# Context tiles loaded singly, the K weight in four row pieces, and the first K projections run chunk by chunk

## The edit

Context tiles are loaded one per transfer, each with a semaphore of its own. The K weight is loaded, rounded and split in four pieces of 128 rows; all four low parts are made by VectorE, and the low part of the first half of Q by GpSimd. The first four K jobs, each with its own bank, run together. For the tokens of tiles 0 and 1 and then for those of tiles 2 and 3, TensorE takes weight chunk after chunk, and for each chunk the three products of all four jobs, with 256 columns. The last chunk of the second half is done job by job. The token transposes follow after all four jobs. The token loads are issued after the biases of K and Q, and the broadcast biases and the route scale later than before. The Q weight's first half goes where pieces 0 and 1 were. The dummy matmuls are 14 rather than 34. All numbers of `TIMES`, and which engine moves which transposed probabilities, are new.

```diff
-HALVES = (("k", 0), ("k", 1), ("q", 0), ("q", 1), ("v", 0), ("v", 1), ("o", 0), ("o", 1))
+HALVES = (("k", 0), ("k", 1), ("k", 2), ("k", 3), ("q", 0), ("q", 1), ("v", 0), ("v", 1), ("o", 0), ("o", 1))
 RAW_HALF = 2
-SPLIT_BY_DVE = (2, 3, 4, 6, 7)
+SPLIT_BY_DVE = (0, 1, 2, 3, 5, 6, 8)
...
-STARTUP_JOBS = (("tc", 0), ("tc", 1), ("tc", 2), ("tc", 3), ("k", 0, 0), ("k", 1, 0), ("tx", 0), ("tx", 1), ("k", 2, 0),
-                ("tx", 2), ("tx", 3), ("k", 3, 0), ("tc", 4), ("tc", 5), ("q", 0, 0), ("tc", 6), ("tc", 7), ("q", 1, 0))
+STARTUP_JOBS = (("tc", 0), ("tc", 1), ("tc", 2), ("tc", 3), ("k", 0, 0), ("k", 1, 0), ("k", 2, 0), ("k", 3, 0), ("tx", 0),
+                ("tx", 1), ("tx", 2), ("tx", 3), ("tc", 4), ("tc", 5), ("q", 0, 0), ("tc", 6), ("tc", 7), ("q", 1, 0))
+STARTUP_BANKS = (0, 1, 2, 3, 4, 0, 1, 7, 2, 3, 4, 0, 1, 2, 3, 4, 0, 1)
+FIRST_STEPS = (("job", "tc", 0), ("job", "tc", 1), ("first", 0, 0), ("first", 0, 1), ("job", "tc", 2), ("first", 0, 2),
+               ("job", "tc", 3), ("first", 0, 3), ("first", 1, 0), ("first", 1, 1), ("first", 1, 2),
+               ("job", "k", 0, 0), ("job", "k", 1, 0), ("job", "k", 2, 0), ("job", "k", 3, 0))
...
-WARM = {("job", "tc", 0): 7, ("job", "tc", 2): 9, ("begin", "k", 0, 0, 0): 7, ("job", "tx", 1): 2, ("job", "tx", 3): 5, ("begin", "q", 0, 0, 0): 4}
+WARM = {("job", "tc", 0): 7, ("job", "tc", 1): 1, ("first", 0, 0): 6}
...
-                def load_c(pair):
-                    blk, first = divmod(2 * pair, TB)
-                    sp.dma_start(c_in[blk][:, first:first + 2, :],
-                                 ctx_in[0, 2 * pair * P:2 * (pair + 1) * P, :].rearrange("(t p) d -> p t d", p=P)
-                                 ).then_inc(got_c[pair], 16)
+                def load_k_piece(c):
+                    sp.dma_start(raw_of("k", c), weight_in["k"][c * P:(c + 1) * P, :]).then_inc(got_k[c], 16)
...
+                def load_c(t):
+                    sp.dma_start(c_in[t // TB][:, t % TB, :], ctx_in[0, t * P:(t + 1) * P, :]).then_inc(got_c[t], 16)
...
                 load_c(0)
-                load_raw_weight("k", 0)
                 load_c(1)
-                load_raw_weight("k", 1)
-                load_x(0)
-                load_x(1)
+                load_k_piece(0)
+                load_k_piece(1)
+                load_c(2)
+                load_k_piece(2)
+                load_c(3)
+                load_k_piece(3)
                 load_bias("k", bk)
                 load_bias("q", bq)
...
+                    elif kind == "load_x":
+                        load_x(args[0])
+                    elif kind == "load_sel":
+                        sp.dma_start(sel_raw[:], sel).then_inc(got_sel, 16)
                     elif kind == "load_rest":
-                        sp.dma_start(sel_raw[:], sel).then_inc(got_sel, 16)
...
+                def first_products(g, half, c):
+
+                    tokens = slice(half * 2 * P, half * 2 * P + 2 * P)
+                    for m, (a, s) in enumerate(PRODUCTS):
+                        last = pe.matmul(job_bank(("k", g, 0))[:, tokens], w["k"][a][:, c, g * P:g * P + P],
+                                         c_t[s][:, 2 * half:2 * half + 2, c], start=(c == 0 and m == 0),
+                                         stop=(c == C - 1 and m == 2), skip_group_check=True)
+                    return last
...
+                    if kind == "first":
+                        half, c = args
+                        if c == 0:
+                            pe.wait_ge(job_free, nth("evac", "tc", 2 * half + 1))
+                        if half == 0:
+                            wait_weight_lo(pe, weight_number("k", c))
+                        for g in range(GROUPS):
+                            last = first_products(g, half, c)
+                    elif kind == "job" and args[0] == "k" and args[2] == 0:
+                        first_products(args[1], 1, C - 1).then_inc(job_full, 1)
+                    elif kind in ("job", "begin"):
```

More of the change, by code:

```diff
@@ L57 @@
 VALUES_ON_FOUR = 32
-WARM = {("job", "tc", 0): 7, ("job", "tc", 2): 9, ("begin", "k", 0, 0, 0): 7, ("job", "tx", 1): 2, ("job", "tx", 3): 5, ("begin", "q", 0, 0, 0): 4}
+WARM = {("job", "tc", 0): 7, ("job", "tc", 1): 1, ("first", 0, 0): 6}
 PV_TILES = ((0, 1, 2, 3, 4), (3, 4, 5, 6, 7))
 LN_ORDER = tuple(range(NT))
-MOVED_BY_ACT = tuple(c == "1" for c in "00100111010010000011110011111100101101000101011011110010111101010010011110101101011111111111111111000001100111100101110010010111")
+MOVED_BY_ACT = tuple(c == "1" for c in "10000111110111010100010011111001110100010111011101110111001101010110111011110111010111111110000111101100010000010010011101111111")
@@ L63 @@
 TIMES = {
-        "job": (460, 504, 1040, 1084, 1314, 1408, 1503, 1597, 1691, 1785, 1880, 1972, 2049, 2143, 2237, 2332, 2496,
[5 rows of a table removed]
[L70 to L87, removed]
[5 rows of a table removed]
-        "mask": (4026, 4060, 4094, 4128, 4297, 4344, 4392, 4440, 4616, 4663, 4711, 4758, 5247, 5295, 5342, 5390,
[8 rows of a table removed]
-        "exp": (4077, 4126, 4176, 4225, 4362, 4480, 4540, 4600, 4680, 4887, 4947, 5008, 5562, 5680, 5740, 5801,
[8 rows of a table removed]
@@ L111 @@
-        "invert": (4269, 4290, 4806, 4847, 4962, 5083, 5755, 5997, 6416, 6691, 7393, 7759, 7861, 8090, 8097, 8655,
[4 rows of a table removed]
-        "norm": (4294, 4340, 4385, 4430, 4831, 4887, 4944, 5000, 5056, 5112, 5168, 5225, 5781, 5837, 6255, 6311,
[8 rows of a table removed]
-        "turn": (4467, 4490, 4595, 5089, 5112, 5228, 5262, 5354, 5391, 5465, 5564, 5598, 6480, 6514, 6630, 6664,
[8 rows of a table removed]
-        "move": (4515, 4813, 4813, 5138, 5172, 5302, 5339, 5413, 5450, 5525, 5624, 5671, 6540, 6574, 6746, 6888,
[8 rows of a table removed]
-        "load_stack": (10703, 11980, 14118, 15644),
[3 rows of a table removed]
@@ L147 @@
-        "o_hi": (8221, 10192, 11053, 13345, 16203, 18860, 20530, 23532),
-        "o_lo": (8594, 10661, 12848, 13518, 16286, 19919, 23117, 23688),
-        "load_res": (13396, 22517),
-        "raw": (12508, 13441, 14073, 15934, 16922, 17047, 17172, 17561, 18259, 18418, 19010, 19281, 19671, 19796,
[4 rows of a table removed]
-        "split": (13985, 15384, 16859, 17361, 17608, 18217, 18809, 19019, 19470, 19522, 20241, 20961, 21012, 21382,
[4 rows of a table removed]
-        "split_lo": (16788, 16913, 17038, 17427, 18125, 18284, 18876, 19147, 19537, 19662, 20307, 21069, 21362,
[4 rows of a table removed]
@@ L165 @@
-        "out": (14038, 14129, 14238, 14433, 14542, 14697, 15177, 15268, 15384, 15612, 15850, 15994, 24005, 24164,
-        24255, 24687, 24778, 24870, 25097, 25188, 25279, 26164, 26255, 26799),
-        "hidden": (16942, 17064, 17149, 17217, 17520, 17588, 17656, 17724, 17976, 18044, 18112, 18409, 18780,
[8 rows of a table removed]
-        "act_hi": (17311, 17818, 18503, 19421, 20192, 21149, 21792, 22362, 23368, 23963, 25055, 26122, 26644,
-        27325, 28009, 28718, 29315, 29808, 30421, 30950, 31443, 31988, 32532, 33077, 33690, 34235, 34712, 35256,
@@ L178 @@
-        35800, 36345, 36891, 37435),
-        "act_lo": (17419, 17893, 18645, 19485, 20365, 21213, 21856, 22478, 23432, 24255, 25119, 26186, 26709,
-        27389, 28074, 28782, 29400, 29936, 30486, 31014, 31576, 32052, 32666, 33142, 33754, 34299, 34776, 35321,
-        35865, 36411, 36955, 37501),
-        "value": (17810, 17878, 18273, 18341, 18558, 18626, 18969, 19055, 19191, 19259, 19464, 19875, 19943, 20075,
[8 rows of a table removed]
-        "add": (18050, 18151, 18401, 18467, 18705, 18771, 19062, 19148, 19309, 19676, 19805, 19979, 20046, 20168,
[8 rows of a table removed]
@@ L200 @@
-        "final": (29541, 29607, 33740, 35953, 37906, 37973, 38039, 38105),
-        "res_bias": (14122, 14383, 15238, 15765, 23225, 23350, 23850, 25296),
-        "out_evac": (14355, 14897, 15501, 16111, 24373, 24987, 25525, 26916),
[6 rows of a table removed]
[L209 to L214, removed]
+        "job": (475, 590, 864, 1011, 1158, 1201, 1348, 1421, 1567, 1714, 1860, 2007, 2043, 2080, 2116, 2154, 2231,
[5 rows of a table added]
@@ new lines @@
+        "round": (552, 667, 1332, 1425, 2066, 2124, 2182, 2240, 2393, 2441, 2489, 2540, 2619, 2667, 3028, 3086,
+        3229, 3398, 3746, 4243, 4572, 5360, 7705, 8340, 8578, 8844, 9061, 9282, 9727, 10565, 12728, 13496),
+        "evac": (616, 731, 1407, 1489, 2139, 2206, 2272, 2338, 2457, 2517, 2577, 2637, 2696, 2756, 3101, 3167,
+        3293, 3471, 3819, 4381, 4645, 5451, 5654, 6054, 6364, 6778, 7264, 7778, 8413, 8644, 8908, 9125, 9346, 9812,
+        10692, 11162, 11675, 12156, 12802, 13570),
@@ new lines @@
+        "store": (2220, 2286, 2352, 2457, 3900, 4461, 4725, 5531, 9892, 10772, 12882, 13650),
+        "load_weight": (961, 2412, 2722, 4250, 9282, 9952),
+        "weight": (715, 820, 1050, 1280, 2298, 3134, 4805, 4900, 12260, 12416),
+        "weight_lo": (790, 887, 1117, 1347, 2408, 4116, 5208, 5208, 12370, 12676),
+        "load_context": (1006,),
```

(89 more changed lines are left out.)

## What the kernel has to compute

```python
def reference(x, ctx, Wq, bq, Wk, bk, Wv, bv, Wo, bo, expert_sel, keys, values, route_scale):
    # x, ctx: (8, 1024, 512); 16 heads of 32
    q, k, v = layernorm(x) @ Wq + bq, ctx @ Wk + bk, ctx @ Wv + bv
    scores = q_heads @ k_heads.T / sqrt(32)            # kept where |key - query| <= 128
    x = x + merge(softmax(scores) @ v_heads) @ Wo + bo
    y = layernorm(x)
    p = sigmoid(y @ expert_sel.T)                      # 16 experts, top 4 chosen, gates normalised
    h = relu(y @ keys[e])                              # 512 -> 128
    return x + sum_over_top4(gate[e] * (h @ values[e]))
```

## Baseline

| what | before |
|---|---|
| time, median of 3 runs | 390.31 us (390.14 to 391.37) |
| profiled execution, its own time | 389.95 us |
| span of the profiled execution, slowest core | 388.2 us |
| spans of the eight cores | 385.9 to 388.2 us |
| TensorE (PE) busy | 378.7 us, 98% |
| VectorE (DVE) busy | 284.9 us, 73% |
| ScalarE (ACT) busy | 194.3 us, 50% |
| GpSimd (POOL) busy | 180.3 us, 46% |
| TensorE's share of the chain that ended last | 91% |

### One profiled run, no edit

One profiled execution on the slowest core, in us unless ns is written; L12 is line 12 of the kernel. 1 busy time (PEld: TensorE's weight loads), 2 busy tenths in 40 slices (PEclk: granted clock), 3 DMA queues, 4 the chain that ended last, 5 costly groups with the idle time before them and its releaser, 6 DMA issues.

```text
span 388.2 us, 7052 instructions; the slowest of 8 cores (385.9 to 388.2 us)
## 1 busy us (share of the span) xinstructions
PE 378.7 (98%) x2238; PEld 298.8 (77%) x2238; DVE 284.9 (73%) x724; ACT 194.3 (50%) x487; POOL 180.3 (46%) x229
## 2 busy tenths in 40 slices
PE   6999999999999999999999999999999999999996
PEld 4888768776868787767887887888778788888884
DVE  1764887889777988979887674287859955664666
ACT  3245783578887796877546544114323332342211
POOL 3500174254553378574743749334425345553431
PEclk9899999999999999999999999999999999999999
DMA  7771436000597496662230252311514344253402
GB/s 200 199 244 64 134 127 176 1 3 3 162 206 183 117 243 159 129 135 57 81 84 30 82 157 77 94 54 27 136 54 124 95 108 108 81 137 83 135 1 108
DMA packets 38452, 42.69 MB, mean 110 GB/s; under 512 B 3328, under 2 KB 23808, under 8 KB 38416
## 3 DMA queue, kind: packets, MB, share of 16 engines
q1 hardware_dynamic: 37552, 40.68, 39.2%
q10 hardware_dynamic: 864, 1.57, 1.1%
HBM read 34.90 MB, written 6.82 MB: 107 GB/s over the span
## 4 chain that ended last, share of the span: by engine, by line
PE 91%; DVE 3%; DMA 2%; issue 2%; ACT 1%; DVEq 0%; SPq 0%; ACTq 0%
PE bank L1143 22%; PE bank L1168 20%; PE bank L1009 12%; PE bank L1066 11%; PE bank L1018 6%; PE bank L1086 5%; PE bank L1105 5%; PE bank L1031 3%; PE bank L1050 3%; DMA c_in<-ctx_dram 2%; PE bank L1000 2%; PE bank L971 1%; DVE x L947 1%; PE bank L1123 1%; PE bank L1115 1%
## 5 line engine op out<-in xcount | busy, mean ns | idle before, releaser
L669 POOL TENSOR_SCALAR probs<-probs,row_inv 128x384 f32<-128x384 f32 (+1 forms) x128 | 71.0, 570 | 87.4 <-DVE row_inv L860 87.3
L947 DVE SCALAR_TENSOR_TENSOR x<-bank,gates,x 128x512 f32<-128x512 f32 x128 | 89.7, 743 | 17.8 <-PE bank L1168 17.6
L732 ACT ACTIVATE probs<-neg_scores,neg_max 128x384 f32<-128x384 f32 (+1 forms) x128 | 74.7, 588 | 11.6 <-DVE neg_max L851 11.5
L687 POOL TENSOR_TENSOR values_lo<-raw_expert,values_hi 128x512 fp32r<-128x512 f32 x32 | 41.3, 1291 | 76.8 <-ACT values_hi L770 76.8
L851 DVE CUSTOM_DVE_ANT_0 neg_scores<-bank,window 128x384 f32<-128x384 f32 (+1 forms) x128 | 62.7, 516 | 8.8 <-PE bank L1031 4.1
L778 ACT ACTIVATE active_hi<-bank 128x512 fp32r<-128x512 f32 x32 | 19.2, 598 | 83.5 <-PE bank L1143 60.5
L1066 PE MATMUL bank<-ident,probs 128*128 128x128 f32 x352 | 52.4, 277 | 0.6 <-ACT probs_t L514 0.6
L1168 PE MATMUL bank<-values_hi,active_hi 128*128 128x512 f32 x128 | 51.4, 402 | 0.0
L1143 PE MATMUL bank<-x_t_hi,keys_hi 128*128 128x512 f32 x128 | 50.5, 394 | 0.8 <-DVE active_lo L935 0.8
L1066 PEld LDWEIGHTS bank<-ident,probs 128*128 128x128 f32 x352 | 40.6, 141 | 13.1 <-issue 3.7
L1168 PE MATMUL bank<-values_hi,active_lo 128*128 128x512 f32 x128 | 50.0, 391 | 0.0
(11 more groups left out here) (120 smaller groups left out, 658.0 us busy)
## 6 DMA issues: line engine op xcount, KB each, us to landing
raw_expert<-L_ffn_keys_dram SPq DMA_DIRECT2D x32, 256.0 KB, 3.2
raw_expert<-L_ffn_values_dram SPq DMA_DIRECT2D x32, 256.0 KB, 2.7
stack_k<-k_scratch SPq DMA_DIRECT2D x12, 320.0 KB, 7.5
stack_q<-q_scratch SPq DMA_DIRECT2D x12, 256.0 KB, 4.9
c_in<-ctx_dram SPq DMA_DIRECT2D x4, 512.0 KB, 8.5
x_in<-x_dram SPq DMA_DIRECT2D x4, 512.0 KB, 8.5
k_scratch<-k_stage SPq DMA_DIRECT2D x4, 512.0 KB, 4.5
q_scratch<-q_stage SPq DMA_DIRECT2D x4, 512.0 KB, 4.0
```

Source lines behind the costliest of these rows:

```text
L669: pool.tensor_scalar(p, p, row_inv[:, u % RING:u % RING + 1], 1.0, ALU.mult, ALU.mult).then_inc(normed, 1)
L687: pool.tensor_tensor(split_w[what][1][:, n % 2, :], raw_expert[number % NRAW][:], split_w[what][0][:, n % 2, :].bitcast(F32), ALU.subtract ...
L732: act.activation(probs[:, u % RING, lo:hi], neg_scores[:, u % NSM, lo:hi], ACT.Exp, bias=neg_max[:, u % RING:u % RING + 1], scale=-1.0, ac ...
L947: dve.scalar_tensor_tensor(out=x2[blk][:, t, :], in0=bank[value_ring(n * TB + t)][:], scalar=gates[:, blk, t, e:e + 1], in1=x2[blk][:, t, ...
```

## Forecast, written ahead of the run

TensorE was taken to bound the kernel: 6.7 us gained at the start, less 3.5 us for new waits and 0.2 us for less hidden weight loads, net 3.0 us, giving 387.3 us, between 385.2 and 390.0.

## Measured

Change in run time: -0.32%.

The changed kernel takes 389.32 us (median of 22 runs) against 390.53 us for the kernel before, measured beside it 22 times. The ratio is 0.9968, with a 95% interval of 0.9953 to 0.9983: 0.3% faster, 1.2 us. Forecast were 3.0 us and 387.3 us.

What follows compares the result with a forecast made beforehand.

Steps and rivals of the forecast that it cites:

- TensorE's lead at the start: Up to the first scores: three of eight K chunks done by 13.7 us, 4.1 us; with dummies and clock, 6.7 us ahead.
- the 0.5 us for products at full clock: First K products, which ran at a low clock before, run at full clock: 0.5 us gained.
- The sum: TensorE's own work at the start: 4.1 us of K chunks, 2.1 us of dummies, 0.5 us of clock, 6.7 us ahead.
- a matmul of 256 columns: K products: half the columns cost half the time, twelve taking 1.4 us; 0.2 us put on less hidden weight loads.
- What is given back ahead of Q: Before Q's first product: new waits for tokens, the Q weight and VectorE's four K low parts take back 3.5 us.
- The Q weight no longer held ScalarE up: Ahead of Q: its weight held ScalarE until 23.06 us; without broadcast biases ahead of it, it should land earlier; no separate size.
- Late tokens: Ahead of Q: token loads issued behind two biases put the last token transpose 2 us later relative to the work ahead.
- The dummies: Between K products at the start: dropping dummy matmuls of 1.16 us and 0.92 us, with a smaller group, saves 2.1 us.
- the low clock only as a rival: Clock stays low through K, tokens 4 us late: K up to 5 us more, 391.8 us; no chance of its own.
- From the first score on: Later stages: the net 3.0 us survives to the end; the new order counts as zero, give or take 1 us.

## Review

### Why the prediction was wrong about the size

**The outcome.** The change made the kernel 1.2 us faster (ratio 0.9968, 0.9953 to 0.9983), where 3.0 us were forecast. The main cause of the missing time is a collision of two engines that the change itself set up, and the low TensorE clock behind it. The low part of the Q weight's first half now runs on GpSimd (2.34 us) at the moment when VectorE wants to normalise the fourth token tile. VectorE's instruction takes up to 2.68 instead of 0.54 us, TensorE idles 3.4 instead of 1.3 us, and in seven of eight cores its clock falls, so that the first Q job takes up to 5.46 instead of 3.0 us. With a single wait added, so that GpSimd starts behind VectorE, all eight cores took 0.54 us and the kernel 386.1 us (0.9894 of before).

**TensorE's lead at the start: right in kind, 1 us too large.** The prediction put three of eight chunks of K ahead of 13.7 us, and the next work began at 13.35 to 13.84 us on the cores, 13.63 us on the slowest. The clock from 10 to 15 us was 1.00, as forecast, where the slowest core before had 0.66. But the other seven cores had 1.00 there before the change too, so the 0.5 us for products at full clock was to be had on one core only. The sum said TensorE's own work would be 6.7 us ahead. Counted up to the first Q product without any waits (the gap begins at 23.65 us in the median core; 0.44 us for the fourth token tile and 0.88 us for two context tiles follow), it would have stood at 25.0 us instead of 30.65: 5.7 us ahead. Two more terms were short: a matmul of 256 columns comes every 0.119 us and not every 0.114 us, 0.5 us over 96 of them where 0.2 us were put, and the transpose of the fourth context tile moved behind 13.7 us, 0.4 us. One went the other way: the 2.1 us of dummies are those of nine matmuls, and the group of two that the text names with them is worth 0.46 us more.

**What is given back ahead of Q: this step failed.** The prediction put 3.5 us on the waits for tokens, the Q weight and VectorE, and nothing on what GpSimd's new work does to VectorE. The kernel gave back 4.45 us before the first Q product (5.7 less the 1.25 us by which it started earlier). Without the collision that would have been 2.15 us, for with the wait added Q starts 3.55 us earlier than before, at 27.1 us. So the ordinary waits were overestimated, and 2.3 us of collision were not in the sum at all; the low clock then takes a further 0.7 us on the median core up to the first score (9.3 us from the first Q product against 8.6 us with the wait). The Q weight no longer held ScalarE up, as forecast: on the eight cores before, ScalarE waited 2.1 to 6.7 us for it, and on none after. The collision could be read in the kernel before, from the timeline of its slowest core and the durations (shortest, median and longest, in ns) of its four normalising instructions:

```profile
16.11 2.40 POOL L655 TENSOR_TENSOR wk_lo<-raw_weight,wk_hi 128x1024 fp32r<-128x1024 f32 x1
...
17.44 2.42 DVE L820 TENSOR_SCALAR x_in<-x_in,ln_mv,ln_rs 128x512 f32<-128x512 f32 x3
...
21.77 0.54 DVE L820 TENSOR_SCALAR x_in<-x_in,ln_mv,ln_rs 128x512 f32<-128x512 f32 x1
```

```profile
L820 DVE TENSOR_SCALAR x_in<-x_in,ln_mv,ln_rs x4: 534/542/1353, 17.4 to 21.8; 128x512 f32<-128x512 f32 x4
```

There GpSimd's low part of K stood beside the same VectorE instruction. Three of the four took 0.53 to 0.55 us; the first took 1.35 us and ended 0.28 us behind GpSimd's (17.44 + 1.35 against 16.11 + 2.40). All eight cores show it, with 1.20 to 1.37 us. On this core it cost nothing, as TensorE had K to do; on four others TensorE waited 0.3 to 1.0 us for that tile.

**Late tokens: wrong.** The tokens did come later (statistics began at 13.4 us before and at 15.7 us after, medians of the cores), but with their loads issued first again, on top of the added wait, the kernel took 386.4 us, no less than the 386.1 us without. By the order of its steps VectorE begins with the tokens when the low part of the fourth context tile is made, at 15.3 to 15.8 us in the changed kernel; on two of its eight cores it then still waited for tokens, 0.3 and 0.7 us. With the loads first the statistics began at 15.2 us, and with the wait alone at 15.3 us.

**The dummies: wrong as a pure gain.** The 2.1 us of dummy matmuls were counted as saved. Before, they stood between the token transposes and ahead of Q, where TensorE now waits, and no core's clock fell between 15 and 40 us. With 13 put into the gap ahead of the fourth token tile, and nothing else, the kernel took 387.7 us: 1.6 us faster than without, though TensorE does more. The prediction had the low clock only as a rival, from 10 to 15 us on and through K; it came at 25 us, behind a gap and not in short bursts. It needs no collision: with the Q weight's low part on VectorE again the collision was gone, and the clock still fell on six of eight cores in the profiled execution; the kernel took 389.5 us (0.9988 of before). What decides whether it falls stays open.

**The slowest core decides: left out.** The median core's first score came 1.15 us earlier, and one core's came 3.9 us ahead of before's median (35.95 against 39.85 us), but one core's only at 40.5 us. In five cores VectorE's instruction was held up although its record starts level with GpSimd's or up to 0.06 us ahead, and in two more GpSimd had started 0.36 and 0.75 us ahead. With the low clock that follows, the first Q job then took 3.2 to 5.5 us on the seven. Over the runs of the changed kernel the slowest core's span is 387.5 us and the fastest's 383.2 us (medians), and in every one the slowest core's mean granted clock is only 0.989 to 0.996. With the wait added the two are 384.3 and 383.2 us: the fastest core gains nothing, and the others come up to it.

**From the first score on: right.** The prediction let the lead survive to the end and counted the new order elsewhere as zero, give or take 1 us. The lead of 1.15 us at the first score was 1.75 us at the first output projection, 1.4 us at the first expert product and 0.9 us at the last.

### What to carry to other kernels

When work moves from VectorE to GpSimd to relieve VectorE, look at what VectorE does in those very microseconds, and at the ends rather than the starts: an instruction that ends the same 0.3 us behind a GpSimd instruction on core after core, and is up to five times shorter where it gets ahead, is waiting inside its own duration, where no table of idle time shows it. A wait on the less urgent of the two engines can be worth more than moving the work: here it gave 3.2 us, and moving the work back to VectorE gave nothing. Before dummy matmuls are dropped, ask which gap they covered; count them as a saving only where TensorE has real work to put in their place. Where the slowest core makes the time, read all cores: one that is much faster than the rest shows what the others lose.

### What the runs showed of the hardware

- A VectorE tensor-by-scalar instruction on 128x512 float32 in SBUF took 0.54 us alone and 1.20 to 2.74 us beside a GpSimd subtraction with both inputs in SBUF. On the core where VectorE got ahead, GpSimd's took 2.70 instead of 2.34 us. The Trainium skill, "SBUF — State Buffer", section "Who interferes with whom", says that the two engines share a pair of ports, that one instruction holds it whole, and that the other blocks; it names the tensor-by-scalar form among those that can take the pair. The traces agree: 2.67 us is GpSimd's 2.34 us and a rest of 0.3 us. In all 23 cases where VectorE was held up (eight cores of the kernel before, seven of the changed one, three with the dummies, five with the token loads first) its instruction ended 0.28 to 0.29 us behind GpSimd's. The section of the Trainium skill also says that a VectorE instruction with one SBUF input and outside those modes doesn't contend; here four such, one input of each in PSUM, took 2.48 us beside a GpSimd instruction on core 6 of the changed kernel, and 2.47 us on core 4 with GpSimd done, which agrees.
- A recorded start ahead of the other engine's is not enough to get ahead: VectorE's record starts 0.05 us ahead of GpSimd's on core 4 of the changed kernel, where it was held up, and 0.06 us ahead on core 6, where it was not. Over the 24 meetings in the traces of the changed kernel, of the dummies and of the token loads first, VectorE got ahead in all seven where its record starts 0.061 to 0.066 us ahead, in none of the thirteen where it starts 0.057 us or less ahead, or behind, and in two of the four at 0.058 and 0.059 us.
- The same idle time does not always lower the clock. In the second set of runs with Q's low part on VectorE, waits of 1.28, 0.58 and 0.88 us on core 0 came with a granted clock of 0.64 from 25 to 30 us and 5.41 us for twelve products of 512 columns; waits of 1.28, 0.58 and 1.19 us on core 2 left it at 1.00, with 3.01 us for the twelve. The low level is the 1.2 GHz one: on core 4 of the changed kernel the granted clock was 0.50 over a stretch of such products alone. What decides between the two stays open.
- One low spell can nearly double the cost of a gap: on core 4 of the changed kernel 3.42 us of idle time before the fourth token tile's transpose were followed by 5.46 us for twelve products that take 2.98 us at full clock.
